# A two-layer graph network on one core: when and where the second pass over the adjacency matrix begins

**Profile.** How to read it: one execution, slowest core, us unless ns; L and a number is a source line. 1 busy time by engine, 2 the same in 40 slices (tenths; PEclk the granted TensorE clock), 3 DMA queues, 4 the chain that set the end, 5 groups by cost and what they waited for, 6 DMA issues and landing times. The chain is left out here.

```text
span 730.3 us, 14925 instructions
## 1 busy us (share of the span) xinstructions
PE 613.1 (84%) x6750; PEld 329.4 (45%) x6750; DVE 513.4 (70%) x325; ACT 107.9 (15%) x371; POOL 50.7 (7%) x73
## 2 busy tenths in 40 slices
PE   0899999999999999999989648767768787777872
PEld 0755666666666666666657612222223232222221
DVE  6998666666666966666643598757887787878761
ACT  3122222222222222222222100000000000000000
POOL 0700000000000000000000220101011010110103
PEclk9999999999999999999999669999889889989998
DMA  8999999999999999899019989999999999999940
GB/s 236 349 349 349 344 342 341 327 316 308 309 299 315 299 293 290 290 290 290 2 34 213 213 175 353 347 354 366 358 373 359 362 374 354 364 360 352 364 141 13
DMA packets 177891, 214.81 MB, mean 294 GB/s; under 512 B 11644, under 2 KB 136356, under 8 KB 177828
## 3 DMA queue, kind: packets, MB, share of 16 engines
q1 hardware_dynamic: 141072, 158.61, 69.0%
q10 hardware_dynamic: 35220, 53.93, 23.7%
q0 software_dynamic: 1536, 1.31, 0.6%
HBM read 211.21 MB, written 1.31 MB: 291 GB/s over the span
## 5 line engine op out<-in xcount | busy, mean ns | idle before, releaser
L747 DVE STREAM_TRANSPOSE big<-big 128x2048 f32<-128x2048 f32 x100 | 221.7, 2278 | 103.7 <-PE H L428 103.6
L545 PE MATMUL H<-big,e_sb 128*64 128x512 f32 x800 | 207.4, 669 | 81.2 <-DVE big L803 81.2
L803 DVE STREAM_TRANSPOSE big<-big 128x4096 f32<-128x4096 f32 x50 | 219.4, 4424 | 41.6 <-DMA big<-in_adj_dram 41.6
L421 PE MATMUL H<-big,t_sb 32*64 32x512 f32 x2560 | 178.5, 595 | 2.3 <-ACT t_sb L591 2.3
L398 PE MATMUL TT<-big,e_sb 128*64 128x256 f32 x1600 | 176.2, 379 | 0.0
L545 PEld LDWEIGHTS H<-big,e_sb 128*64 128x64 f32 x800 | 61.9, 152 | 211.5 <-issue 144.7
L398 PEld LDWEIGHTS TT<-big,e_sb 128*64 128x64 f32 x1600 | 113.2, 137 | 55.0
L591 ACT COPY t_sb<-TR 32x126 f32<-32x126 f32 x320 | 81.7, 255 | 277.3 <-PE TR L410 273.0
L428 PE MATMUL H<-big,t_sb 32*64 32x256 f32 x1280 | 101.7, 376 | 0.0
L421 PEld LDWEIGHTS H<-big,t_sb 32*64 32x64 f32 x2560 | 91.4, 133 | 20.8 <-issue 9.6
L428 PEld LDWEIGHTS H<-big,t_sb 32*64 32x64 f32 x1280 | 49.5, 132 | 54.1 <-PE H L428 28.3
(11 more groups left out here) (122 smaller groups left out, 189.4 us busy)
## 6 DMA issues: line engine op xcount, KB each, us to landing
big<-in_adj_dram SPq DMA_DIRECT2D x132, 1024.0 KB, 10.5
big<-in_adj_dram ACTq DMA_DIRECT2D x32, 1024.0 KB, 16.9
big<-in_adj_dram SPq DMA_DIRECT2D x32, 512.0 KB, 16.0
big<-in_adj_dram ACTq DMA_DIRECT2D x32, 512.0 KB, 16.9
big<-in_adj_dram SPq DMA_DIRECT2D x8, 256.0 KB, 13.8
big<-in_adj_dram ACTq DMA_DIRECT2D x8, 256.0 KB, 14.6
big<-in_x_dram SPq DMA_DIRECT2D x5, 256.0 KB, 5.9
res<-cen ACTq DMA_DIRECT2D x16, 64.0 KB, 6.0
```

The costliest lines, as they stand in the source:

```text
L421: return pe.matmul(H[r][HALF * a:HALF * a + HALF, :], t_sb[p, i % 2, b, :], main[p, b, a, :, :], start=(i == 0 and b == 0), stop=(i == PAN ...
L545: mm = pe.matmul(H[R % 2][a:a + HALF, :], f_sb[:, column_tile(v, part, c), :], unit_t(R * HALVES + h)[:, c, :], start=(h == 0 and c < 2), ...
L747: dve.transpose(dst.rearrange("p b q k -> p q b k"), natural(s).rearrange("p q (b c) -> p q b c", c=BLK)).then_inc(flipped, 1)
L803: dve.transpose(unit_t(h).rearrange("p c (b k) -> p b c k", k=BLK), strip_in(n)[:, :, part * HC * BLK:(part + 1) * HC * BLK] .rearrange("p ...
```

**Old kernel.**

| what | value |
|---|---|
| median of 3 runs | 730.26 us (729.26 to 738.86) |
| profiled execution, its own time | 732.05 us |
| its span | 730.3 us |
| TensorE matmul busy | 613.1 us (84%) |
| VectorE busy | 513.4 us (70%) |
| ScalarE busy | 107.9 us (15%) |
| moved by DMA | 214.81 MB, mean 294 GB/s |

**Task.**

```python
h = relu(layernorm(x))
e = h + par * (diag * h @ W)                  # users and items have their own W, diag, par
y = adj @ (adj.T @ e)                         # layer one
x = x + layernorm(y) * gamma + beta + h
f = relu(layernorm(x))
neigh = (adj @ f) / (sum(adj, axis=1) + 1)    # layer two
out = x + concat([f, neigh]) @ W1.T
```

**Patch.** The places of the strips and of the turned halves in `big` are moved, so that strips 0 and 1 fit into ring places that the last two panels have already freed, and strip 2 and the first two turned halves fit into the panel buffers. Strip 0 is asked for when chunk 94 of 100 has been read, strip 1 at chunk 98, strip 2 at the end of layer one, and strip 3 when strip 0 has been turned. The first two halves (`EARLY`) are turned while the last panel is multiplied. The row means are computed by VectorE after the third half, with a bank and a scale of their own (`rs_f` for the second norm). At the end, the last half is turned in two pieces, the output of the group before the last comes after it, and the last group's eight stores are issued by SyncE (three), ScalarE (three) and GpSimd (two).

```diff
         def strip_in(n):
-            at = n % 3 * SLOT
+            at = (0, SLOT, FLIP0 + 2 * HC * GW)[n % 3]
         def unit_t(h):
-            at = UNIT0 + h % PLACES * HC * GW
+            at = (FLIP0, FLIP0 + HC * GW, 2 * SLOT)[h % PLACES]
-        per_tile = H[0]
+        per_tile = H[2]
-        STRIP_AFTER = [(ALL - 1, PANELS - 1), (ALL, PANELS - 1), (ALL, PANELS - 1)]
+        STRIP_AFTER = [(ALL - RING + SLOT // CHUNK, 0), (ALL - RING + 2 * SLOT // CHUNK, 0), (ALL, PANELS)]
+        EARLY = 2
@@ sync
-                    sp.wait_ge(panel_used, 4 * STRIP_AFTER[n][1])
-                    sp.wait_ge(rest_odd, 2 * CB * STRIP_AFTER[n][1])
+                    if STRIP_AFTER[n][1]:
+                        sp.wait_ge(panel_used, 4 * STRIP_AFTER[n][1])
+                        sp.wait_ge(rest_odd, 2 * CB * STRIP_AFTER[n][1])
...
+            sp.wait_ge(obuf_ready, GROUPS)
+            for n in range(0, 3):
+                dst, src = last_rows(n)
+                sp.dma_start(dst, src).then_inc(stored_last, 16)
@@ gpsimd
+                else:
+                    for n in range(6, 8):
+                        dst, src = last_rows(n)
+                        pool.dma_start(dst, src).then_inc(stored[R % 2], 16)
@@ tensor
-            pe.wait_ge(hsq_ready, 3)
+            pe.wait_ge(hsq_ready, BANKS)
...
+                        if R == GROUPS - 1 and h == HALVES - 1 and c == HC // 2:
+                            pe.wait_ge(unit_t_full, R * HALVES + h + 2)
@@ scalar
+            def first_strips(n):
+                act.wait_ge(shared, STRIP_AFTER[n][0])
+                act.wait_ge(flipped, STRIP_AFTER[n][0])
+                for g in range(2, 4):
+                    for dst, src in strips(g, n):
+                        act.dma_start(dst, src).then_inc(unit_full[n], 16)
+            def next_strips(n):
+                act.wait_ge(unit_t_full, turned_by(n - 3))
+                for g in range(2, 4):
+                    for dst, src in strips(g, n):
+                        act.dma_start(dst, src).then_inc(unit_full[n % 3], 16)
...
+                if PANELS - 3 <= i < PANELS - 1:
+                    first_strips(i - PANELS + 3)
...
-            for n in range(3):
-                act.wait_ge(shared, STRIP_AFTER[n][0])
-                act.wait_ge(flipped, STRIP_AFTER[n][0])
-                for g in range(2, 4):
-                    for dst, src in strips(g, n):
-                        act.dma_start(dst, src).then_inc(unit_full[n], 16)
+            first_strips(2)
+            next_strips(3)
...
+            act.wait_ge(obuf_ready, GROUPS)
+            for n in range(3, 6):
+                dst, src = last_rows(n)
+                act.dma_start(dst, src).then_inc(stored_last, 16)
@@ vector
+            def turn_quarters(h):
+                n = h // HALVES * SPLITS + h % HALVES // 2
+                dve.wait_ge(unit_full[n % 3], loaded(n))
+                dve.wait_ge(unit_used, h - PLACES + 1)
+                for c in range(0, HC, HC // 2):
+                    dve.transpose(unit_t(h)[:, c:c + HC // 2, :].rearrange("p c (b k) -> p b c k", k=BLK),
+                                  strip_in(n)[:, :, c * BLK:(c + HC // 2) * BLK]
+                                  .rearrange("p b (c k) -> p b c k", k=BLK)).then_inc(unit_t_full, 1)
+            dve.wait_ge(panel_used, 4 * (PANELS - 1))
+            dve.wait_ge(rest_odd, 2 * CB * (PANELS - 1))
+            for h in range(EARLY):
+                turn_half(h)
             dve.wait_ge(panel_used, 4 * PANELS)
...
-            dve.wait_ge(mean_psum, 1)
-            dve.tensor_tensor(x1_mean[:, :], means[:, 0], rs[:, :], ALU.mult).then_inc(dve_chain, 1)
-            dve.tensor_scalar(rdeg[:, :], means[:, 1], 1.0, None, ALU.add).then_inc(dve_chain, 1)
...
-            dve.wait_ge(x1_mean_ready, 1)
             dve.wait_ge(c1std_ready, 1)
-            inverse()
+            inverse(rs_f)
...
+            def row_means():
+                dve.wait_ge(mean_psum, 1)
+                dve.tensor_tensor(x1_mean[:, :], means[:, 0], rs[:, :], ALU.mult).then_inc(dve_chain, 1)
+                dve.tensor_scalar(rdeg[:, :], means[:, 1], 1.0, None, ALU.add).then_inc(dve_chain, 1)
...
-                    turn_half(R * HALVES + h)
-                    if h == 3 and R:
+                    if R == GROUPS - 1 and h == HALVES - 1:
+                        turn_quarters(R * HALVES + h)
+                    elif R or h >= EARLY:
+                        turn_half(R * HALVES + h)
+                    if R == 0 and h == EARLY:
+                        row_means()
+                    if h == (3 if R < GROUPS - 1 else HALVES - 1) and R:
                         group_out(R - 1)
```

More of the change, by code:

```diff
@@ L92, in gnn_kernel @@
         rs = sb("rs", [P, TILES])
+        rs_f = sb("rs_f", [P, TILES])
         sn = sb("sn", [P, TILES])
@@ L113, in strip_in @@
             w = SW if n % SPLITS < 2 else SW // 2
-            at = n % 3 * SLOT
+            at = (0, SLOT, FLIP0 + 2 * HC * GW)[n % 3]
             return big[:, at:at + w * GW // BLK].rearrange("p (b c) -> p b c", c=w)
-        UNIT0 = 3 * SLOT
         def unit_t(h):
-            at = UNIT0 + h % PLACES * HC * GW
+            at = (FLIP0, FLIP0 + HC * GW, 2 * SLOT)[h % PLACES]
             return big[:, at:at + HC * GW].rearrange("p (c r) -> p c r", c=HC)
-        TEMP = UNIT0 + PLACES * HC * GW
+        TEMP = FLIP0 + 2 * HC * GW + SLOT
+        assert 2 * SLOT + HC * GW <= FLIP0 and 2 * HC * GW <= FLIP
         hT = big[:, TEMP:TEMP + 6 * 512].rearrange("p (b n) -> p b n", b=6)
@@ L226, in gnn_kernel @@
         stored = [sem("stored0"), sem("stored1")]
+        stored_last = sem("stored_last")
         x_v = x.rearrange("(c p) e -> p c e", p=P)
@@ L273, in turned_by @@
             return n // SPLITS * HALVES + (2, 4, 5)[n % SPLITS]
-        STRIP_AFTER = [(ALL - 1, PANELS - 1), (ALL, PANELS - 1), (ALL, PANELS - 1)]
+        STRIP_AFTER = [(ALL - RING + SLOT // CHUNK, 0), (ALL - RING + 2 * SLOT // CHUNK, 0), (ALL, PANELS)]
+        EARLY = 2
+        def turned_by(n):
+            return n // SPLITS * HALVES + (2, 4, 5)[n % SPLITS]
         assert ALL % RING == 0
@@ L301, in gnn_kernel, with last_rows @@
         means = per_tile[:, 0:2 * TILES].rearrange("p (c t) -> p c t", c=2)
+        def last_rows(n):
+            R, j, r = GROUPS - 1, n // 2, n % 2
+            return out_rest[2 * (R - 8) + r, j], obuf[BLK * j:BLK * j + BLK, R % 2, 2 * r:2 * r + 2, :]
         block = ctx.enter_context(nc.Block())
@@ L325, in _ @@
                         sp.dma_start(dst, src).then_inc(unit_full[n % 3], 16)
-            for u in range(2):
-                sp.wait_ge(stored[u], 64 * 4 + 128)
+            sp.wait_ge(obuf_ready, GROUPS)
+            for n in range(0, 3):
+                dst, src = last_rows(n)
+                sp.dma_start(dst, src).then_inc(stored_last, 16)
+            sp.wait_ge(stored[0], 64 * 4 + 128)
+            sp.wait_ge(stored[1], 64 * 4 + 32)
+            sp.wait_ge(stored_last, 16 * 6)
         @block.gpsimd
@@ L357, in _ @@
                 pool.wait_ge(obuf_ready, R + 1)
-                for j in range(4):
-                    if R < 8:
+                if R < 8:
+                    for j in range(4):
                         pool.dma_start(out_main[R // 4, R % 4, j], obuf[BLK * j:BLK * j + BLK, R % 2, :, :])\
                             .then_inc(stored[R % 2], 16)
-                    else:
+                elif R < GROUPS - 1:
+                    for j in range(4):
                         for r in range(2):
@@ L638, in _ @@
                     n = R * SPLITS + v + 3
[L639 to L643, removed]
+                    if 3 < n < UNITS:
+                        next_strips(n)
                     if v == 0:
@@ L669, in link, with inverse @@
                 dve.wait_ge(dve_chain, chain[0])
-            def inverse():
-                link(dve.reciprocal(rs[:, :], s2[:, :]))
-                link(dve.tensor_tensor(sn[:, :], rs[:, :], rs[:, :], ALU.mult))
+            def inverse(of):
+                link(dve.reciprocal(of[:, :], s2[:, :]))
+                link(dve.tensor_tensor(sn[:, :], of[:, :], of[:, :], ALU.mult))
                 link(dve.tensor_tensor(sn[:, :], sn[:, :], s1[:, :], ALU.mult))
                 link(dve.tensor_scalar(sn[:, :], sn[:, :], -0.5, 1.5, ALU.mult, ALU.add))
-                link(dve.tensor_tensor(rs[:, :], rs[:, :], sn[:, :], ALU.mult))
+                link(dve.tensor_tensor(of[:, :], of[:, :], sn[:, :], ALU.mult))
             dve.memset(t_sb[:, :, :, E - 1:E], 1.0)
@@ L713, in _ @@
             dve.wait_ge(std_ready, 1)
-            inverse()
+            inverse(rs)
             for k in range(CHUNKS):
@@ L845, in _ @@
             dve.tensor_scalar(s1[:, :], s1[:, :], 1.0 / E, EPS, ALU.mult, ALU.add).then_inc(c1var_ready, 1)
-            dve.wait_ge(x1_mean_ready, 1)
             dve.wait_ge(c1std_ready, 1)
-            inverse()
+            inverse(rs_f)
             for b in range(BANKS):
```

(10 more changed lines are left out.)

**After the run.** Change in run time: -3.9%.

The kernel after the change takes 705.98 us (median of 4 runs, 700.83 to 707.03) against 732.75 us of the kernel before (4 runs): a ratio of 0.961, 95% interval 0.953 to 0.970. Faster by 3.9%; forecast were 708.5 us and a range of 702 to 717. The forecast was a gain of 21.5 us, counted from 730 us; measured against the four runs before, the gain is 26.8 us.

What follows compares the result with a forecast made beforehand. The prediction took layer two to be bound by loading the adjacency. It summed 11.5 us for one strip more loaded, 5 us for the restart and 5 us for the tail to 21.5 us, thus 708.5 us, range 702 to 717.

Steps and rivals of the forecast that it cites:

- The mechanism: Layer two: loading the adjacency binds it, so the end follows when the stream runs gapless and how much is loaded by then.
- one strip of 4.19 MB more in the core at the restart: Start of layer two's gapless loads: one strip more already loaded, worth 11.5 us at 366 GB/s.
- the prediction's rival: Loads between 440 and 700 us: turning and matmuls free buffers too late, lead given back, 725 us; chance within 2% 0.16.
- that wait: Before the restart: the fourth half's turn waits about 5 us for TensorE's first half, so about 1 us goes back.
- The restart: Between the layers: ScalarE hands over four transfers instead of six, so loads restart sooner; net 5 us.
- The proportion, four transfers for six: ScalarE's hand-over before the second norm's squares: in proportion to its transfers it ends 5 us sooner, perhaps 8.
- The tail: End of the kernel: last stores on three queues and the last half turned in two pieces, together 5 us.
- The stores on three queues: End of the kernel: last stores, issued one by one over 4.22 us on GpSimd, save about 3 us.
- Turning the last half in two pieces: End of layer two: turning the last half in two pieces saves some 2 us.

**Why the prediction was right.**

**The mechanism held: the end follows the stream of loads.** The prediction said that layer two is bound by loading the adjacency, and that one strip of 4.19 MB more in the core at the restart (when the stream of loads begins to run without gaps) is worth its whole transfer, 11.5 us. With that one strip's load held back to the restart, and all else of the change kept, the kernel took 718.0 us (715.59 to 720.66) instead of 706.0 (700.83 to 707.03): 12.0 us. This is the main cause of the measured gain of 26.8 us, its largest single part; the earlier restart comes next. VectorE and TensorE did not take the lead back, as the prediction's rival had it: between 500 and 600 us the changed kernel still moves 365 GB/s while either engine is busy for under 80 us of the 100.

The space for it comes from the empty stretch of the last panels. Strips 0 and 1 go in there, at 185 GB/s in a window (345 to 365 us) that moved 6 GB/s before and in which TensorE is busy throughout either way, and the first strip is turned from 379.99 us under the last panel's matmuls. Neither delays layer one by an amount that shows: the first norm after it reaches its reciprocal (VectorE's first step of the norm's scale) at 401.29 us, before at 400.78, and over all six profiled kernels that moment lies between 399.85 and 402.55 us.

The early turn itself starts the stream no sooner. From the features to the restart it is 13.3 us now and was 11.8 us. VectorE turns two halves in it either way; now the row means (0.9 us) stand between the two, and the second waits 0.5 us for TensorE's first half. The prediction had put about 1 us on that wait and nothing on the means; together they are 1.5.

**The restart was mis-sized: 5 us forecast, 7.1 us measured, and its cause was told by half.** The prediction put it all on ScalarE, whose squares for the second norm waited 15.31 us while it handed six transfers to its queue; four transfers would take proportionally less, 5 us, perhaps 8. The hand-over did shrink, from 15.43 to 6.36 us. But behind this wait stood a second one that the trace before could not show as a loss: VectorE computed the row means ahead of the sums of those squares, and had them at 413.94 us, 2.1 us before the squares even began. Counted from the reciprocal of the first of the two norms between the layers, the features came at 20.9 us before the change. With only the means moved, in the kernel before, it was 21.9 us. With the means put back into the changed kernel, it was 17.1 us. With both it is 11.8 us. So the rest of the change alone, with ScalarE's shorter hand-over, gives 3.8 us, the means alone give none, and together they give 9.1. In the whole time, putting the means back cost 4.9 us between the medians of four runs each. That the diff moves the means was not priced in the prediction at all.

The proportion, four transfers for six, was also a poor rule: it gave 10.3 us for the hand-over, which took 6.36. In the changed kernel ScalarE's queue moved nothing between 403 and 406 us while SyncE's 3.1 MB went first, and the hand-over ended at 407.44 us, as SyncE's transfers were running out. The trace suggests that what counts is what is still ahead on the other queue; no run tried that by itself.

**The tail came out at 4.8 us for 5 forecast, by another sum; that the totals agree is luck.** The stores on three queues bring 3.7 us where 3 us were forecast: the end stands 5.12 us behind the last sum instead of 8.78. Turning the last half in two pieces was to bring 2 us and brings nothing: turned whole, the half was ready at 690.37 us, and TensorE had work until after that. What the prediction did not price is the order. Before the change VectorE stood 2.60 us for the output of the group before the last ahead of turning the last half, and TensorE then stood 2.13 us for that half. With the stores and the whole turn put back and only the new order kept, the stretch from the turn of the last strip but one to the last sum took 21.98 us, against 24.33 us before the change: the order brings 2.35 us. Only 1.1 us of it show between the two profiles of the change, because the first 16 matmuls of that stretch took 6.56 us after it and 5.35 us before, at a granted clock of 0.55 and 0.68 in the mean. With the strip held back they took 3.65 us at 1.00, the upper of the clock's two levels (2.4 GHz; the lower is 1.2). In each of these TensorE had stood 2.1 to 3.3 us for the turned half just before. Without those matmuls the stretch is 16.6 us in all four profiled kernels with the new order, whether the half is turned in pieces or whole, and 19.0 us in both with the old one.

In the two profiles the restart gives 7.1 us (5 forecast), the stream behind it 14.0 (11.5) and the tail 4.8 (5). The stream's 2.5 us above its strip are not explained further: from restart to the turn of the last strip but one, the three profiled kernels without the extra strip took 260.3, 263.7 and 266.3 us, so a single profile is not good to 2.5 us there.

**What to carry to other kernels.**

In a kernel that a stream of loads binds, ask how many bytes are in the core when the stream starts to run without gaps, and when that is. Here a transfer moved into an idle stretch was worth its full duration (12.0 us for one of 11.5), and the early work on it was worth the buffer that it freed. A wait that ends shortly before another one does not show as a loss, but it caps what removing the other brings: here the shorter hand-over without the move of the row means gave 3.8 us, the move alone nothing, and both gave 9.1. Read each row of the chain that is left as if the longest wait were gone. A wait that is still long may cost little, too: after the change ScalarE's squares still wait 6.23 us, but with one strip's hand-over taken away from ahead of them the features came only 0.5 us sooner.

**What the runs showed of the hardware.**

A full DMA share did not mean full rate; the share was 1.06 to 1.07 at either rate below. In the kernel before, SyncE's queue alone (it fills partitions 0 to 63, in transfers of 32 partitions each) held the engines at a full share from 386 to 400 us and moved 213 GB/s, and ScalarE's alone (partitions 64 to 127) 213 GB/s from 406 to 424 us; the two together moved 366 GB/s between 500 and 600 us. The DMA view of the kernel before in those three windows (queue: packets, MB, share of the 16 engines), where q1 is SyncE's and q10 ScalarE's queue:

```profile
DMA packets 1477, 2.98 MB, mean 213 GB/s; under 512 B 32, under 2 KB 32, under 8 KB 1475
q1 hardware_dynamic: 1475, 2.96, 105.5%
...
DMA packets 1935, 3.84 MB, mean 213 GB/s; under 512 B 51, under 2 KB 70, under 8 KB 1935
q10 hardware_dynamic: 1913, 3.82, 106.4%
...
DMA packets 21842, 36.63 MB, mean 366 GB/s; under 512 B 908, under 2 KB 7052, under 8 KB 21839
q10 hardware_dynamic: 10662, 18.03, 52.3%
q1 hardware_dynamic: 10665, 18.02, 52.3%
```

The Trainium skill's page "SBUF — State Buffer", section "Door 1: The DMA port swizzle", says that a transfer to partitions 0 to 63 reaches only half of the memory's ports and tends to about 218 GB/s; the 213 GB/s agree. The Trainium skill's page "SBUF — State Buffer", section "Can I just issue two DMAs to hit both halves?", says that two concurrent transfers to the two halves serialize, at only 6% above a single one. The steady stream here does not agree: two queues on disjoint halves moved 1.7 times what one did.

The two queues did not always share, though. In the kernel after, ScalarE handed over its first transfers at 401.08 us, behind SyncE's of 393.21 us, and from 403 to 406 us its queue moved nothing:

```profile
DMA packets 322, 0.63 MB, mean 209 GB/s; under 512 B 16, under 2 KB 16, under 8 KB 322
q1 hardware_dynamic: 322, 0.63, 106.0%
```

Its first packets stand in the window from 406 to 408.5 us. Why the later queue waits there, no run settles.
